# Key blocks 2 and 3 of a cross-attention turned by DMA, with ScalarE's work reordered and shared with GpSimd

### What is the reference?

```python
q = (norm(x) @ Wq).reshape(2, 256, 16, 128)      # 16 heads, in 8 groups of two
k = (ctx @ Wk).reshape(2, 4096, 8, 128)          # 8 key and value heads
v = (ctx @ Wv).reshape(2, 4096, 8, 128)
scores = einsum("bhtd,bhsd->bhts", q, k) / sqrt(128)
attn = softmax(where(mask, scores, -inf))        # over 4096 keys
x = x + einsum("bhts,bhsd->bhtd", attn, v) @ Wo
```

### Which lines change?

Blocks 2 and 3 go the way of blocks 4 to 7: exponentiated and split one block at a time, turned by DMA, cast. `turn` is left to 8 chunks of a pass instead of 16. Casts of odd chunks move from GpSimd to ScalarE, even ones stay; the splits of the key and output weights move from ScalarE to GpSimd. V has three buffers instead of two, and the split keys three instead of four; the values' weight of a batch takes the queries' buffers in part. ScalarE's and VectorE's lists of what they do beside which chunk are rewritten. The first and last group's own paths keep their turns by TensorE.

```diff
-    KR = 4
-    VR = 2
+    KR = 3
+    VR = 3
...
-    PIECES = {0: 1, 1: 1, 2: 2, 4: 2, 6: 2}
+    PIECES = {0: 1, 1: 1, 2: 1, 3: 1, 4: 2, 6: 2}
     BESIDE = {0: (1, 2), 1: (1, 3)}
     BESIDE.update({2 + t: (2, t) for t in range(GRP * RT)})
-    BESIDE.update({7 + 2 * t: (4, t) for t in range(GRP * RT)})
-    BESIDE.update({15 + 2 * t: (6, t) for t in range(GRP * RT)})
-
-
-    DMA_FROM = 4
+    BESIDE.update({6 + t: (3, t) for t in range(GRP * RT)})
+    BESIDE.update({10 + t: (4, t) for t in range(GRP * RT)})
+    BESIDE.update({16 + 2 * t: (6, t) for t in range(GRP * RT)})
+
+
+    DMA_FROM = 2
+    ITEMS = (2, 3, 4, 6)
     TK = DMA_FROM * NC
     DK = SCH - TK
     PLANES = 3
     UNIT = 2.0 ** 15
-    HALVES = 2 * (SB - DMA_FROM)
+    HALVES = QT * len(ITEMS)
     USES = [len(range(i, HALVES, PLANES)) for i in range(PLANES)]
 
 
-    GROUP_BESIDE = {0: (1, 2), 1: (1, 3), 2: (2, 0), 3: (2, 1), 4: (2, 2), 5: (2, 3), 6: (4, 0), 7: (4, 1), 9: (4, 2), 10: (4, 3),
-                    16: (6, 0), 17: (6, 1), 18: (6, 2), 19: (6, 3)}
-    HIGH_AT = {7: (4, 0), 8: (4, 1), 10: (4, 2), 11: (4, 3), 16: (6, 0), 17: (6, 1), 18: (6, 2), 19: (6, 3)}
-    LOW_AT = {8: (4, 0), 9: (4, 1), 11: (4, 2), 12: (4, 3), 18: (6, 0), 19: (6, 1), 21: (6, 2), 22: (6, 3)}
+    GROUP_EXP = {0: ((1, 2),), 1: ((1, 3), (2, 0)), 2: ((2, 1),), 3: ((2, 2),), 4: ((2, 3),), 5: ((3, 0),), 6: ((3, 1),), 7: ((3, 2),), 8: ((3, 3),),
+                 9: ((4, 0),), 10: ((4, 1),), 11: ((4, 2),), 12: ((4, 3),), 14: ((6, 0),), 16: ((6, 1),), 17: ((6, 2),), 18: ((6, 3),)}
+    HIGH_AT = {2: (2, 0), 3: (2, 1), 4: (2, 2), 5: (2, 3), 6: (3, 0), 7: (3, 1), 8: (3, 2), 9: (3, 3), 10: (4, 0), 11: (4, 1), 12: (4, 2), 13: (4, 3),
+               15: (6, 0), 16: (6, 1), 18: (6, 2), 19: (6, 3)}
+    HIGH_FIRST = (2, 3, 4, 5, 6, 7, 8, 10, 11, 18)
+    LOW_AT = {3: (2, 0), 4: (2, 1), 5: (2, 2), 6: (2, 3), 7: (3, 0), 8: (3, 1), 9: (3, 2), 10: (3, 3), 11: (4, 0), 12: (4, 1), 13: (4, 2), 14: (4, 3),
+              16: (6, 0), 17: (6, 1), 19: (6, 2), 20: (6, 3)}
...
         def probs_of(n, t):
-            return probs(t, n * BANK, (n + 2) * BANK).rearrange("p (k n) -> p k n", k=2 * NC)
+            return probs(t, n * BANK, (n + PIECES[n]) * BANK).rearrange("p (k n) -> p k n", k=chunks(n))
+
+        def plane(i, n, w):
+            return planes[:, i % PLANES, 0:chunks(n), w, :]
...
+        def cast_on_scalar(k):
+            return k % 2 == 1
...
                         query_load(b, g + 1)
-                    for n in range(2, SB):
-                        if n >= DMA_FROM and n % 2 == 0:
-                            turn_by_dma(b, u, n)
-                        if n + 1 < SB:
-                            values_load(b, g - 1, n + 1, u)
+                    for n in range(3, SB + 1):
+                        if n - 1 == ITEMS[-1]:
+                            turn_by_dma(b, u, n - 1)
+                        if n < SB:
+                            values_load(b, g - 1, n, u)
                         else:
                             values_load(b, g, 0, u + 1)
+                        if n - 1 in ITEMS[:-1]:
+                            turn_by_dma(b, u, n - 1)
 
                 group(1, u0, True, False)
...
             def pt_cast(b, u, k):
                 pool.wait_ge(s["pv_done"], u * SCH + (k - PT + 1))
-                if k % NC == 0:
+                if k // NC in ITEMS and k % NC == 0:
                     for t in range(QT):
-                        i = half_of(k // NC // 2 * 2, t)
+                        i = half_of(k // NC, t)
                         pool.wait_ge(t_ld[i % PLANES], planes_used(b, u, i) + 16)
                 pool.sem_inc(s["scores_seen"], 1)
                 for i in range(2):
                     nc.gpsimd.tensor_copy(pt_pair(k, i), turned_pair(k, i)).then_inc(s["pt_cast"], 1)
 
-            def output_low(u):
+            def output_split(b, u):
+                pool.wait_ge(s["wo_ld"], u * 16 + 16)
+
+                pool.wait_ge(s["pt_full"], turns(b, u) + 1)
+                pool.sem_inc(s["scores_seen"], 1)
+                nc.gpsimd.tensor_copy(woh[:, :, :], wo_sb[:, :, :]).then_inc(s["w_hi"], 1)
                 pool.wait_ge(s["w_hi"], wo_count(u))
                 nc.gpsimd.tensor_tensor(wol[:, :, :], wo_sb[:, :, :], woh[:, :, :].bitcast(F32), ALU.subtract).then_inc(s["w_lo"], 1)
 
-            def keys_low(u):
+            def keys_split(b, u):
+                pool.wait_ge(s["wk_ld"], u * 16 + 16)
+
+                if not (isinstance(u, int) and u == 0):
+                    pool.wait_ge(s["keys_hi"], k_count(b, u - 1, SB - 1))
+                pool.sem_inc(s["scores_seen"], 1)
+                nc.gpsimd.tensor_copy(wh[:, :, :], wf[:, :, :]).then_inc(s["w_hi"], 1)
                 pool.wait_ge(s["w_hi"], wk_count(u))
                 nc.gpsimd.tensor_tensor(wl[:, :, :], wf[:, :, :], wh[:, :, :].bitcast(F32), ALU.subtract).then_inc(s["w_lo"], 1)
...
             def group(b, u, last=False):
+                values_low(u, 1)
+                values_low(u, 2)
+                output_split(b, u)
                 for n in range(SB):
                     if n >= DMA_FROM:
                         for q in range(NC):
-                            pt_cast(b, u, n * NC + q)
-                    if n < SB - 1:
-                        values_low(u, n + 1)
-                    else:
-                        values_low(u + 1, 0)
-                    if n == 3:
-                        output_low(u)
+                            if not cast_on_scalar(n * NC + q):
+                                pt_cast(b, u, n * NC + q)
+                    if 1 <= n <= SB - 3:
+                        values_low(u, n + 2)
                     if n == SB - 2 and not last:
-                        keys_low(u + 2)
+                        keys_split(b, u + 2)
+                values_low(u + 1, 0)
...
+            def pt_cast(b, u, k):
+                act.wait_ge(s["pv_done"], u * SCH + (k - PT + 1))
+                if k // NC in ITEMS and k % NC == 1:
+                    for t in range(QT):
+                        i = half_of(k // NC, t)
+                        act.wait_ge(t_ld[i % PLANES], planes_used(b, u, i) + 16)
+                for i in range(2):
+                    act.activation(pt_pair(k, i), turned_pair(k, i), ACT.Copy).then_inc(s["pt_hi"], 1)
...
-                act.activation(planes[:, i % PLANES, :, 0, :], probs_of(n, t), ACT.Copy, scale=UNIT).then_inc(s["a_done"], 1)
+                act.activation(plane(i, n, 0), probs_of(n, t), ACT.Copy, scale=UNIT).then_inc(s["a_done"], 1)
 
             def values_high(u, n):
                 act.wait_ge(v_ld, v_count(u, n) + 16)
 
                 if not (isinstance(u, int) and u == 0 and n < VR):
-                    act.wait_ge(s["pv_done"], u * SCH + (n - VR + 1) * NC)
+                    act.wait_ge(s["pv_done"], u * SCH + ((n - VR + 1) * NC if n >= VR else (-NC, 0, -2 * NC)[n]))
...
-                            if k in GROUP_BESIDE:
-                                exp_piece(u, *GROUP_BESIDE[k])
-                            if k in HIGH_AT:
+                            if k in HIGH_FIRST:
                                 plane_high(b, u, *HIGH_AT[k])
+                            for item in GROUP_EXP.get(k, ()):
+                                exp_piece(u, *item)
+                            if k in HIGH_AT and k not in HIGH_FIRST:
+                                plane_high(b, u, *HIGH_AT[k])
+                            if k >= TK and cast_on_scalar(k):
+                                pt_cast(b, u, k)
+                            if k == 0:
+                                values_high(u, 1)
                             if n == 0 and q == KEYS_BESIDE:
                                 query_high(u + 1, R)
                                 keys_high(R, 2, op)
+                            if k == 3:
+                                values_high(u, 2)
                             if q == NC - 1:
-                                if n < SB - 1:
-                                    values_high(u, n + 1)
-                                else:
+                                if 1 <= n <= SB - 3:
+                                    values_high(u, n + 2)
+                                elif n == SB - 1:
                                     values_high(u + 1, 0)
...
-                                v.wait_ge(s["pt_cast"], casts(b, u) + (n - DMA_FROM) * (2 * NC))
+                                v.wait_ge(s["pt_cast"], casts(b, u) + (n - DMA_FROM) * NC)
+                                v.wait_ge(s["pt_hi"], u * SCH + n * NC)
...
-                    pe.wait_ge(s["pt_cast"], casts(b, u) + (k - TK + 1) * 2)
+                    if cast_on_scalar(k):
+                        pe.wait_ge(s["pt_hi"], u * SCH + k + 1)
+                    else:
+                        pe.wait_ge(s["pt_cast"], casts(b, u) + k - TK + 2)
...
```

(73 more changed lines are left out.)

3 lines of the change are left out of this document (removed).

### Where does the old version spend its time?

How to read it: one execution, slowest core, us unless ns; L and a number is a source line. 1 busy time by engine, 2 the same in 40 slices (tenths; PEclk the granted TensorE clock), 3 DMA queues, 4 the chain that set the end, 5 groups by cost and what they waited for, 6 DMA issues and landing times. The chain is left out here.

```text
span 1994.9 us, 30932 instructions
## 1 busy us (share of the span) xinstructions
PE 1855.7 (93%) x9598; PEld 1517.2 (76%) x9598; DVE 1110.9 (56%) x2335; ACT 938.9 (47%) x1839; POOL 634.9 (32%) x689
## 2 busy tenths in 40 slices
PE   9999898898899899999988988998988999999998
PEld 6787676676677778877766766777765688999997
DVE  3667676676776756676766767766656641000002
ACT  3204575575675673045746656656736442122111
POOL 0300525525525533005255255254563120000001
PEclk9999999999999999999999999999999999999999
DMA  8651533533533535515335335335310817467552
GB/s 245 214 191 48 112 89 90 112 87 87 116 84 82 115 120 193 198 48 111 88 87 116 83 90 112 80 88 111 114 35 2 315 52 262 185 263 264 211 185 66
DMA packets 356241, 256.84 MB, mean 129 GB/s; under 512 B 245701, under 2 KB 294981, under 8 KB 352064
## 3 DMA queue, kind: packets, MB, share of 16 engines
q1 hardware_dynamic: 352000, 247.33, 43.5%
q10 hardware_dynamic: 2880, 4.55, 0.7%
q0 software_dynamic: 1280, 3.93, 0.6%
HBM read 151.50 MB, written 45.81 MB: 99 GB/s over the span
## 5 line engine op out<-in xcount | busy, mean ns | idle before, releaser
L1207 PE MATMUL crs_ov<-crs_pt,crs_vh 128*128 128x512 f32 x1024 | 428.9, 421 | 91.6 <-POOL crs_pt L687 70.8
L677 POOL TENSOR_TENSOR crs_vl<-crs_vraw,crs_vh 128x512 fp32r<-128x512 f32 x128 | 165.0, 1289 | 785.7 <-ACT crs_vh L783 785.6
L1207 PEld LDWEIGHTS crs_ov<-crs_pt,crs_vh 128*128 128x128 f32 x1024 | 198.8, 194 | 179.7 <-issue 83.6
L954 DVE SCALAR_TENSOR_TENSOR crs_pt<-crs_tp,crs_pt 128x512 fp32r<-128x512 f32 x288 | 197.5, 687 | 79.3 <-ACT crs_pt L768 77.7
L1185 PE MATMUL crs_ring<-crs_kh,crs_ql 128*128 128x512 f32 x512 | 217.6, 425 | 0.3 <-DVE crs_kl L964 0.3
L970 DVE CUSTOM_DVE_ANT_0 crs_more<-crs_ring,crs_maskb 128x512 f32<-128x512 f32 x256 | 173.3, 685 | 64.8 <-PE crs_ring L1185 64.5
L757 ACT ACTIVATE crs_prob<-crs_prob,crs_nmax 128x1024 f32<-128x1024 f32 (+1 forms) x160 | 157.1, 983 | 107.0 <-DVE crs_nmax L975 107.0
L1207 PE MATMUL crs_ov<-crs_pt,crs_vl 128*128 128x512 f32 x512 | 206.3, 403 | 0.0
L1185 PE MATMUL crs_ring<-crs_kh,crs_qh 128*128 128x512 f32 x512 | 203.9, 398 | 0.0
L1185 PE MATMUL crs_ring<-crs_kl,crs_qh 128*128 128x512 f32 x512 | 203.5, 397 | 0.0
L768 ACT ACTIVATE crs_pt<-crs_tp 128x512 fp32r<-128x512 f32 x280 | 167.1, 609 | 46.9 <-PE crs_tp L1194 45.6
(11 more groups left out here) (286 smaller groups left out, 3643.9 us busy)
## 6 DMA issues: line engine op xcount, KB each, us to landing
moe_w<-in_L_ffn_w SPq DMA_DIRECT2D x48, 1024.0 KB, 12.0
v_scratch<-crs_more SPq DMA_DIRECT2D x64, 512.0 KB, 2.9
crs_vraw<-v_scratch SPq DMA_DIRECT2D x128, 256.0 KB, 2.7
ex_w<-in_L_ffn_w SPq DMA_DIRECT2D x16, 1024.0 KB, 13.1
crs_prob<-in_ctx SPq DMA_DIRECT2D x16, 512.0 KB, 4.4
crs_wo<-in_L_xattn_Wo SPq DMA_DIRECT2D x16, 512.0 KB, 3.9
moe_w<-in_L_ffn_sw SPq DMA_DIRECT2D x8, 1024.0 KB, 13.5
qry_wq<-in_L_xattn_Wq SPq DMA_DIRECT2D x16, 256.0 KB, 4.0
```

The source lines that it names most:

```text
L677: nc.gpsimd.tensor_tensor(vl[:, n % VR, :, :], vraw[:, n % 2, :, :], vh[:, n % VR, :, :].bitcast(F32), ALU.subtract).then_inc(s["v_lo"], 1)
L954: v.scalar_tensor_tensor(ptl[:, k % PT, :], tp[k % PT][:, :], UNIT, pth[:, k % PT, :].bitcast(F32), ALU.mult, ALU.subtract).then_inc(s["pt ...
L1207: m = pe.matmul(ov[:, :], a[:, k // NC % VR, k % NC, :], w[:, k % PT, :], start=k == 0 and i == 0, stop=k == SCH - 1 and i == 2)
```

### How long did it take before?

| what | value |
|---|---|
| median of 3 runs | 1996.99 us (1996.57 to 1999.85) |
| the profiled execution | 1996.65 us, span 1994.9 us |
| TensorE matmuls busy | 1855.7 us (93%) |
| VectorE busy | 1110.9 us (56%) |
| ScalarE busy | 938.9 us (47%) |
| GpSimd busy | 634.9 us (32%) |
| TensorE's waits for GpSimd's casts before the product with V, cross-attention | 62.3 us in 31 waits, longest 4.9 us |
| TensorE's waits for VectorE's low part before that product | 15.8 us in 55 waits |
| transposes by DMA | 112, 4.4 us each in the median from issue to landing |

### What happened to the run time?

The kernel now needs 4.6% more time.

The changed kernel takes 2089.64 us (median of 4 runs, 2084.78 to 2093.99) against 1997.41 us before: ratio 1.0459, 95% interval 1.0442 to 1.0476. It is 92 us slower; 1948 us was forecast.

What follows compares the result with a forecast made beforehand. TensorE bounds the kernel before; after the change ScalarE paces the middle: 50 us to chunk 19, 19 us of products and scores, 2 us of waits, about 72 us a pass, 49 us less over 14 passes: 1948 us (1905 to 1992).

Steps and rivals of the forecast that it cites:

- Over one pass TensorE is the bound: In one pass of the kernel before, TensorE was busy 68.59 of 75.46 us and ScalarE 46.17, so TensorE bounds it.
- The saving of 2.8 us a pass for eight turns: On TensorE, a turn's four transposes hold it 0.35 us; taking eight turns out of a pass saves 2.8 us.
- The wait for GpSimd's cast, 4.4 us a pass: TensorE's largest wait, behind a V split late in ScalarE's list; most of 4.4 us could go with three V buffers.
- The 62.3 us behind the 4.4: TensorE's waits for GpSimd's cast in all, taken as 4.4 us in each of 14 passes.
- ScalarE's 57 us a pass: ScalarE's work in a changed pass: some 57 us in place of 46, after added casts, planes and exponentials, fewer splits and weights.
- The 50 us in the 72 us a pass: ScalarE's list up to chunk 19 takes 50 us, where TensorE could be there after about 43 us.
- (50 less 43, and 2): TensorE's waits: ScalarE's 50 us up to chunk 19 against TensorE's possible 43 us, plus 2 us of waits after it.
- The 2030 us of the slower way: Three planes buffers carry 16 transposes; ScalarE's waits add 8 us, a pass takes 78 us, program 2030 us; chance slower 0.15.

### Why was the prediction wrong?

**The main cause.** The change took work from TensorE that was not on the path, and put work and waits into the lists that were. With 24 of the 64 transposes of each pass left out of the kernel before, and nothing else changed, the time stayed at 1997.18 us against 1998.13 us (ratio 0.9999, interval 0.9987 to 1.0011). So the transposes saved are worth nothing as long as the split of each chunk into high and low part takes its time (the change takes out those splits too, which this run keeps): the 37 us came back as waits for that split, 18.9 us before and 56.0 us then. What the change added made a pass 81.55 us long in place of 75.46 us. TensorE waits at the first chunk of a block that is turned by DMA for its cast: 9.9 us in one pass, in five blocks, where it had been 5.6 us in three. After such waits its granted clock is lower, 0.92 in place of 0.98 over the pass. Its idle time grew by 4.6 us a pass. Its busy time grew by 1.4 us although 32 transposes are gone, which is some 3.5 us by the run with 24 left out (2.6 us for 24); so the lower clock costs some 5 us by this estimate, about as much as the waits.

**Why the casts come late.** In the changed kernel's cross-attention TensorE waits 141.5 us for GpSimd's casts. 109.2 us of it end at a cast that stood in GpSimd's list behind a V split (the low part of a block of V), which waits for ScalarE's high part; 32.3 us, at block 4, end at a cast that had to wait for a landing, the arrival of a block turned by DMA. With the V split moved behind the casts and all casts on GpSimd (2055.07 us), 124.5 of 125.8 us end at casts that wait for a landing. So the route by DMA comes late by itself, and the V split in front of the casts adds to it.

**No one part of the change carries the loss**, and the parts do not add up:

| parts of the change in the kernel | us | ratio to before |
|---|---|---|
| none | 1997 to 1998 | 1 |
| V buffers, key buffers, weights on GpSimd | 2018.65 | 1.0094 |
| the same and odd casts on ScalarE | 2051.62 | 1.0264 |
| the same and blocks 2 and 3 by DMA, casts all on GpSimd | 2055.07 | 1.028 |
| the same with both | 2063.99 | 1.0336 |
| everything, V's low split ahead of the casts too | 2089.64 | 1.0459 |

The DMA route, with the lists rewritten for it, costs 36 us on the second line and 12 us where the casts are shared; shared casts cost 33 us without that route and 9 us with it; V's split ahead of the casts costs 26 us at the end, and 11 us where blocks 2 and 3 are turned by TensorE. Each of them makes the first cast of a turned block late, and the later hides the earlier: that reading fits the traces, where the waits change their reason from run to run. The V split's 26 us also holds the meetings of casts with VectorE's splits (37.8 us of the waited-for casts' time in the changed kernel, 4.9 us with the split moved), and no run parts the two.

**"Over one pass TensorE is the bound" is the first step that failed.** It was read from 68.59 us busy of 75.46 us. But a busy share of 91% leaves room for a chain that ends each stage a little after TensorE: in the first 42 us ScalarE was busy 36.28 us as well, in part with the splits that TensorE's next product needs. The trace showed TensorE's waits for those splits as small (18.9 us in all), and with work taken from TensorE these very waits grew by the same amount. A small wait for another engine can mean that the two run level; it does not mean that there is time to win.

**The saving of 2.8 us a pass for eight turns** was right as work (four transposes hold TensorE for 0.35 us) and, by the run above, worth zero as time.

**The wait for GpSimd's cast, 4.4 us a pass, was to go for the most part.** (The 62.3 us behind the 4.4 cover the first 1260 us; over all of the cross-attention it was 70.8 us, 5.1 us a pass.) It grew to 141.5 us. With three V buffers the V split could be placed earlier, and it was placed ahead of the casts in GpSimd's list, where it waits for ScalarE. Put behind the casts, it gives back 26 us (2063.99 us), and TensorE then waits for ScalarE's casts instead, 75.4 us in place of 18.0 us. Even with neither of these in the way it does not go: with the V and key buffers and the weights' splits alone (2018.65 us), the wait at block 5 behind the V split fell from 58.9 to 5.8 us, and a wait at block 6 for a landing rose from 4.6 to 61.0 us. Behind the wait that was seen, another was due.

**ScalarE's 57 us a pass** was a good sum (59.24 us measured), but the conclusion that its amount sets the pace was not. With its casts cut to a quarter of their columns the kernel took 2069.04 us, 1.5 us a pass less for some 7 us of work, and its waits for a landing before a plane (a float16 part of the probabilities, made for the DMA to turn) rose from 100.8 to 126.3 us. What sets the pace, as far as the runs show, is several lists that wait for each other: planes by ScalarE and VectorE, the turn, the cast by one of two engines, and the product that frees the cast's buffer.

**The 50 us in the 72 us a pass is the term of the sum that failed.** The forecast added 50 us up to chunk 19, at ScalarE's pace, 19 us of products and scores behind it and 2 us of waits. The last two held: in the changed kernel's pass the products and scores from chunk 20 on take 18.8 us (571.48 to 591.58, less a wait of 1.32 us), and the two waits there 2.2 us. But TensorE is through chunk 19 only at 570.60, 60.6 us after the start of the pass. ScalarE's own list up to there ends after 57.3 us: some 50.7 us of work, which is what was added up, and 6.6 us of waits for a landing that the sum put at nothing. The other 3.3 us come behind it, where TensorE, after its wait of 1.95 us at block 4, works at the low clock; the clock stood in no term. That TensorE would wait about 9 us in all (50 less 43, and 2) was near the 9.9 us measured, but it was to wait for odd casts on ScalarE, and in this pass it waited for even ones on GpSimd: the size agrees by luck.

**The 2030 us of the slower way** had the right parts (three planes buffers, ScalarE in order, waits for landings, 8 us of them), but they were held for unlikely, and the V split ahead of GpSimd's casts and the lower clock were in neither way.

**What stays open:** how much of the DMA route's cost is the wait for a free planes buffer. Using each buffer as two halves for the narrow planes moved these waits (100.8 us in the changed kernel, 116.3 us then) and made the kernel slower, 2104.42 us. So it is shown that landings come late, and not why. The collisions of VectorE and GpSimd below were not taken apart either; in the pass read they stretch the casts that TensorE waits for by 2.9 of the 9.9 us.

### What carries over to other kernels?

Before work is taken off the engine with the highest busy share, leave that work out and time the kernel: here one such run (0.9999, with three quarters of the saving taken) would have told that the saving was worth nothing by itself. A wait that is removed can uncover another that was due just behind it, so ask what arrives next. Moving a stage to another route pays only if that route's full round trip, with its place in every in-order list, ends before the consumer gets there; a list entry that waits for another engine must not stand ahead of one that the consumer is waiting for. When several changes each make the same event late, their costs do not add, so undo them in steps and not only one at a time.

### What did the runs show of the hardware?

GpSimd's cast of 128x512 takes 0.61 us, and 1.6 us where it meets VectorE's low split of a plane, which itself takes 1.57 us in place of 1.22. From the timeline of the changed kernel:

```profile
551.15 0.61 POOL L705 CAST crs_pt<-crs_prob 128x512 fp32r<-128x512 f16 x1
...
551.26 1.57 DVE L990 SCALAR_TENSOR_TENSOR crs_planes<-crs_more,crs_planes 128x1024 f16<-128x1024 f32 x1
...
551.71 1.60 POOL L705 CAST crs_pt<-crs_more 128x512 fp32r<-128x512 f16 x1
...
553.37 1.22 DVE L990 SCALAR_TENSOR_TENSOR crs_planes<-crs_more,crs_planes 128x1024 f16<-128x1024 f32 x1
```

The Trainium skill, on the page "SBUF — State Buffer" in the section "Who interferes with whom", says that a VectorE instruction with two SBUF inputs contends with a GpSimd instruction that reads SBUF, and that the pair of ports they share is an exclusive lock. This trace agrees: the split reads the probabilities and the high plane, and the cast at 551.71 ends at 553.31, about one cast (0.5 us) after the split's end at 552.83. In the cross-attention 56 of the 448 casts took more than 0.9 us in the kernel before, and 93 of the 336 in the changed one: more planes and fewer casts on GpSimd gave more such meetings. With V's low split behind the casts it was 48 of 336, so the order of the lists counts too.

TensorE's clock fell after its waits. After the wait of 3.44 us its products start 0.43 us apart for some 6 us, and then 0.23 us apart:

```profile
540.39 0.63 PE L1221 MATMUL crs_ring<-crs_kh,crs_ql 128*128 128x512 f32 x1
540.82 0.63 PE L1221 MATMUL crs_ring<-crs_kl,crs_qh 128*128 128x512 f32 x1
...
546.70 0.39 PE L1221 MATMUL crs_ring<-crs_kh,crs_ql 128*128 128x512 f32 x1
546.93 0.40 PE L1221 MATMUL crs_ring<-crs_kl,crs_qh 128*128 128x512 f32 x1
```

These are the two levels of 1.2 and 2.4 GHz. Such a wait therefore cost more than its length here, and waits spread over the blocks went with a mean granted clock of 0.81 over the middle 36.5 us of the pass.
